# Three warm-up products, staging for all eight tiles, the token list inside the last shared product, and bias products of 128 rows in the gather's wait

## What was changed

- Three products of zeros at the start in place of seven.
- The staging buffer holds all eight tiles, so no tile waits for an earlier one to have left. Its space overlaps that of `hid`, so VectorE waits for the stores of the staged tiles ahead of the first `shared_hid`.
- ScalarE copies the router weights first of all; the block-diagonal matrix of tile 3 is filled by VectorE instead of ScalarE.
- The token list is split in two (`tok_done` 1 and 2) and stands between the two products of the last shared step; the transposes of the first half of the gates go with it, those of the second half stay behind it.
- The gates' transpose `gtp` and the biases `b3p` have 128 rows instead of 18, the rest zero, and the bias products read all 128. VectorE clears them.

```diff
-    WARM = 7
+    WARM = 3
-    ACT_TILES = (1, 3)
-    DVE_TILES = (0, 2, 4, 5, 6, 7)
+    ACT_TILES = (1,)
+    DVE_TILES = (0, 2, 3, 4, 5, 6, 7)
-    xstage = at(exp_reg, "xstage", [P, 4, T])
+    xstage = at(exp_reg, "xstage", [P, NT, T])
-    gt = at(small, "gt", [G, N])
+    gtp = at(small, "gtp", [P, N])
+    gt = gtp[0:G, :]
-    b3m = at(small, "b3m", [G, T])
+    b3p = at(small, "b3p", [P, T])
+    b3m = b3p[0:G, :]
 # gpsimd
             for n in range(lo, hi):
+                if n == 2:
+                    pool.wait_ge(tok_ok, 2)
                 if n < NB:
                     gather(n)
-                if n == AHEAD:
-                    pool.wait_ge(tok_ok, 2)
 # scalar
         def x_row(i):
-            if i % 2 == 0:
-                wait(act, xrow_out[i // 2 % 2], 16 * (i // 4))
             act.wait_ge(mixr_done, i + 1)
-            wait(act, mix_done, i - 3)
-            act.activation(xstage[:, i % 4, :].rearrange("p (k q) -> p k q", k=KC),
+            act.activation(xstage[:, i, :].rearrange("p (k q) -> p k q", k=KC),
...
+        act.wait_ge(router_in, 48)
+        act.activation(rwc[:, :, 0:E], rwraw[:, :, :], ACT.Copy).then_inc(rw_ok, 1)
         act.wait_ge(cond_in, 16)
...
             if i == 0:
-                act.wait_ge(router_in, 48)
-                act.activation(rwc[:, :, 0:E], rwraw[:, :, :], ACT.Copy).then_inc(rw_ok, 1)
                 act.wait_ge(s4_in, 64)
 # vector
-        dve.memset(b3m[:, :], 0.0).then_inc(b3z_ok, 1)
+        dve.memset(b3p[:, :], 0.0).then_inc(b3z_ok, 1)
...
+        dve.memset(gtp[:, :], 0.0).then_inc(gates_ok, 1)
...
         dve.wait_ge(b12_ok, 1)
+        for par in range(2):
+            dve.wait_ge(xrow_out[par], 16 * NT // 4)
         shared_hid(0)
...
         shared_hid(1)
-        shared_hid(2)
         dve.wait_ge(tok_done, 1)
         dve.tensor_scalar(tokx[:, :], bank[3][:, 0:NSLOT], float(N), None, ALU.add).then_inc(tok_ok, 1)
         dve.wait_ge(tok_ok, 1)
-        dve.scalar_tensor_tensor(dstx[:, :], tokx[:, :], float(K), bank[3][:, NSLOT:2 * NSLOT], ALU.mult, ALU.add)\
+        shared_hid(2)
+        dve.wait_ge(tok_done, 2)
+        dve.scalar_tensor_tensor(dstx[:, :], tokx[:, :], float(K), bank[2][:, 0:NSLOT], ALU.mult, ALU.add)\
             .then_inc(tok_ok, 1)
 # tensor
+        def token_list():
+
+            pe.wait_ge(silu_ok, 3)
+            for i in range(TH):
+                mm = pe.transpose(bank[4][0:G, i * P:(i + 1) * P], gates[:, :, i], ident[:, :])
+            mm.then_inc(gt_done, 1)
+            pe.wait_ge(b12_ok, 1)
+            for n in range(K * NT):
+                pe.wait_ge(hot_ok, K + n // NT + 1)
+                mm = pe.matmul(bank[3][:, 0:NSLOT], hotp[:, n, :], hotb[:, n, 0, :], start=(n == 0), stop=(n == K * NT - 1))
+            mm.then_inc(tok_done, 1)
+            for n in range(NT, K * NT):
+                mm = pe.matmul(bank[2][:, 0:NSLOT], hotp[:, n, :], hotb[:, n, 1, :], start=(n == NT), stop=(n == K * NT - 1))
+            mm.then_inc(tok_done, 1)
+
         def shared_products(u):
...
+                if n == 1 and u == 3:
+                    token_list()
...
         shared_products(2)
+        pe.wait_ge(gates_ok, 3)
         shared_products(3)
-
-        pe.wait_ge(gates_ok, 2)
         pe.wait_ge(silu_ok, 4)
-        for j in range(2):
-            for i in range(TH):
-                mm = pe.transpose(bank[4 + j][0:G, i * P:(i + 1) * P], gates[:, :, j * TH + i], ident[:, :])
-            mm.then_inc(gt_done, 1)
-
-        pe.wait_ge(b12_ok, 1)
...
-        mm.then_inc(tok_done, 1)
+        for i in range(TH, NT):
+            mm = pe.transpose(bank[5][0:G, i % TH * P:(i % TH + 1) * P], gates[:, :, i], ident[:, :])
+        mm.then_inc(gt_done, 1)
+        pe.wait_ge(l1_in, 16 * 7)
...
-            pe.matmul(bank[B3BANK[i % len(B3BANK)]][:, :], gt[:, i * P:(i + 1) * P], b3m[:, :], start=True, stop=True)\
+            pe.matmul(bank[B3BANK[i % len(B3BANK)]][:, :], gtp[:, i * P:(i + 1) * P], b3p[:, :], start=True, stop=True)\
                 .then_inc(b3_done, 1)
```

More of the change, by code:

```diff
@@ L125, in adaln_ffn_program @@
     warm = at(r, "warm", [P, T])
-    xstage = at(exp_reg, "xstage", [P, 4, T])
+    xstage = at(exp_reg, "xstage", [P, NT, T])
     r = [toep_at]
     ew = at(r, "ew", [P, RING, WCOLS])
-    assert r[0] >= exp_reg[0]
+    assert r[0] + 2 * SH * HALF * 4 >= exp_reg[0]
     exp_reg = list(r)
@@ L679, in x_row @@
                 act.dma_start(xrow[(i - 1) * P:(i + 1) * P, :].rearrange("(i p) t -> p i t", p=P),
-                              xstage[:, i % 4 - 1:i % 4 + 1, :]).then_inc(xrow_out[i // 2 % 2], 16)
+                              xstage[:, i - 1:i + 1, :]).then_inc(xrow_out[i // 2 % 2], 16)
         def ltr_copy(p):
@@ L745, in _, with gates_copy @@
         act.wait_ge(b12_ok, 1)
+        def gates_copy(j):
+            act.wait_ge(gt_done, j + 1)
+            act.activation(gt[:, j * HALF:(j + 1) * HALF], bank[4 + j][0:G, :], ACT.Copy).then_inc(gt_ok, 1)
         for u in range(4):
@@ L748, in _ @@
         for j in range(2):
-            act.wait_ge(gt_done, j + 1)
-            act.activation(gt[:, j * HALF:(j + 1) * HALF], bank[4 + j][0:G, :], ACT.Copy).then_inc(gt_ok, 1)
+            gates_copy(j)
         def x_copy(n):
@@ L1338, in transpose_mixed @@
             for k in range(KC):
-                mm = pe.transpose(bank[2 * (i % 3)][:, k * P:(k + 1) * P], xstage[:, i % 4, k * P:(k + 1) * P], ident[:, :])
+                mm = pe.transpose(bank[2 * (i % 3)][:, k * P:(k + 1) * P], xstage[:, i, k * P:(k + 1) * P], ident[:, :])
             mm.then_inc(mix_done, 1)
```

## The computation

```python
h = einsum('bct,bcd->bdt', x, W[cond])              # a 32x32 matrix per batch item
scores = softmax(h @ router_w + router_b) + router_bias
gate = top2 of the 16 experts, within the best 2 of 4 groups
y = sum_e gate[:, e] * (silu(h@ew1[e]+eb1[e]) * (h@ew2[e]+eb2[e]) @ ew3[e] + eb3[e])
z = silu(h@sw1+sb1) * (h@sw2+sb2) @ sw3 + sb3
x = x + y + z                                       # then x = x + layer 2 of x
```

## The kernel as it stood

| what | value |
|---|---|
| time, median of 3 (lowest to highest) | 371.08 us (370.57 to 374.64) |
| the profiled execution's own time | 369.3 us |
| its span in the trace | 367.5 us |
| TensorE busy | 337.1 us, 92% |
| VectorE, ScalarE, GpSimd busy | 184.3, 117.5, 102.7 us |
| mean granted clock of TensorE | 0.943 |
| share of TensorE in the chain of work that ended last | 69% |

### Profiler output for the unedited kernel

One profiled execution on the slowest core, in us unless ns is written; L12 is line 12 of the kernel. 1 busy time (PEld: TensorE's weight loads), 2 busy tenths in 40 slices (PEclk: granted clock), 3 DMA queues, 4 the chain that ended last, 5 costly groups with the idle time before them and its releaser, 6 DMA issues.

```text
span 367.5 us, 5442 instructions
## 1 busy us (share of the span) xinstructions
PE 337.1 (92%) x1923; PEld 248.0 (67%) x1923; DVE 184.3 (50%) x366; ACT 117.5 (32%) x203; POOL 102.7 (28%) x131
## 2 busy tenths in 40 slices
PE   8878898999999989999896599899998999999993
PEld 3356687459888778887765334458887877888872
DVE  2636893446848613364258617935420346542267
ACT  0655301013373214363102653572221334222110
POOL 2050000423666776774230000199600000000000
PEclk9998999559999999999999579999999999999997
DMA  6899910155767676999969986000000000110003
GB/s 209 278 340 404 383 45 0 29 192 193 220 194 238 208 243 186 320 361 395 398 248 339 333 307 223 0 3 0 0 2 0 0 3 0 64 52 0 1 2 114
DMA packets 32313, 59.94 MB, mean 163 GB/s; under 512 B 6680, under 2 KB 7548, under 8 KB 32286
## 3 DMA queue, kind: packets, MB, share of 16 engines
q1 hardware_dynamic: 25182, 48.89, 38.2%
q0 software_dynamic: 5056, 8.49, 6.9%
q10 hardware_dynamic: 2048, 2.21, 1.8%
HBM read 55.02 MB, written 12.40 MB: 183 GB/s over the span
## 4 chain that ended last, share of the span: by engine, by line
PE 69%; DVE 11%; DMA 7%; issue 7%; ACT 3%; POOL 3%; ACTq 0%; POOLq 0%; DVEq 0%; SPq 0%
PE bank L1503 13%; PE bank L408 10%; PE bank L410 10%; PE bank L409 10%; PE bank L1476 5%; PE bank L1487 4%; PE bank L1470 3%; PE bank L1569 3%; DMA xrow<-xstage 2%; DMA yg<-ytok 2%; PE bank L1325 2%; DMA xg<-xrow,tokx 1%; DVE acc L1200 1%; DVE upl L1220 1%; PE bank L1407 1%
## 5 line engine op out<-in xcount | busy, mean ns | idle before, releaser
L1503 PE MATMUL bank<-xt,ew 128*128 128x128 f32 x496 | 62.4, 280 | 2.0 <-issue 2.0
L1503 PEld LDWEIGHTS bank<-xt,ew 128*128 128x128 f32 x496 | 59.3, 196 | 4.3 <-issue 4.1
L595 POOL DMA_INDIRECT xg<-xrow,tokx x31 | 33.1, 1067 | 56.3 <-DVE dstx L1025 33.1
L602 POOL DMA_INDIRECT ytok<-yout,dstx x31 | 31.8, 1027 | 30.7 <-DVE yout L1136 21.5
L1284 DVE TENSOR_TENSOR sq<-rel 128x512 f32<-128x512 f32 x16 | 13.4, 837 | 43.3 <-ACT rel L846 43.3
L756 ACT ACTIVATE xt<-bank 128x512 f32<-128x512 f32 x31 | 18.5, 597 | 41.4 <-PE bank L1470 41.3
L1476 PE MATMUL bank<-ew,bhid 128*128 128x512 f32 x62 | 31.6, 595 | 0.0
L1470 PEld LDWEIGHTS bank<-ident,xg 128*128 128x128 f32 x124 | 15.8, 146 | 18.3 <-issue 14.2
L408 PE MATMUL bank<-dnh,sqh 128*128 128x512 f32 x64 | 25.2, 393 | 1.8 <-DVE sql L1292 1.6
L408 PE MATMUL bank<-ah,uph 128*128 128x512 f32 x64 | 25.1, 392 | 0.0
L410 PE MATMUL bank<-dnh,sql 128*128 128x512 f32 x64 | 24.9, 389 | 0.0
(11 more groups left out here) (299 smaller groups left out, 612.0 us busy)
## 6 DMA issues: line engine op xcount, KB each, us to landing
ew<-in_L_ffn_ew SPq DMA_DIRECT2D x51, 256.0 KB, 3.7
ew<-in_L_ffn_ew SPq DMA_DIRECT2D x21, 512.0 KB, 7.8
toep<-kpad SPq DMA_DIRECT2D x4, 1536.0 KB, 11.6
yg<-ytok SPq DMA_DIRECT2D x8, 512.0 KB, 4.6
acc<-in_x SPq DMA_DIRECT2D x4, 512.0 KB, 7.3
xrow<-xstage ACTq DMA_DIRECT2D x4, 512.0 KB, 7.5
upraw<-in_L_ffn_up_w SPq DMA_DIRECT2D x1, 2048.0 KB, 10.4
dnraw<-in_L_ffn_down_w SPq DMA_DIRECT2D x1, 2048.0 KB, 13.3
```

The lines of the kernel that those rows point to most:

```text
L595: pool.indirect_dma_start(xg[:, n % XGS, :], None, xrow, bass.IndirectOffsetOnAxis(ap=tokx[:, n:n + 1].bitcast(U32), axis=0), bounds_check ...
L602: pool.indirect_dma_start(ytok, bass.IndirectOffsetOnAxis(ap=dstx[:, n:n + 1].bitcast(U32), axis=0), yout[:, n % YOS, :], None, bounds_che ...
L1503: mm = pe.matmul(bank[2 + n % 2][:, w * P:(w + 1) * P], ew[:, ring(n), col + k * P:col + (k + 1) * P], xt[:, n % 2, k, :], start=(k == 0), ...
```

## Timing with the edit

Faster: a run takes 4.1% less time than it did.

The kernel after takes 356.53 us (354.72 to 358.41, 4 runs) against 370.98 us of the kernel before in the same comparison: ratio 0.959, with an interval of 0.951 to 0.967. The profiled execution took 356.69 us, its span is 354.8 us. In the first comparison of the experiments one run of the kernel before (375.86 us) was slow, at a lower granted clock, and counts in no ratio; without it that kernel took 370.85 us there.

A forecast was written before the change was run, and what follows sets the result against it. It took the chain through TensorE, the stores of staged tiles and VectorE's routing as the bound in the first 85 us. Savings of 1.7, 3.7, 8.1 and 0.5 us sum to 14 us: 357.0 us, range 352.0 to 363.5.

The forecast's parts named there:

- The clock in the gather's wait: Bias products, transposes, last two products and first expert block: 128 rows bring TensorE's clock up from 0.50, saving 8.1 us.
- The detail that the clock would be low for the first two products: Bias products: clock full after two of them at the latest, so six take 6.9 us, not 10.57.
- The padding costs no time of its own: Bias products: 128 rows counted at no extra cost, six taking 6.9 us, not 10.57.
- Staging for all tiles: Staging of tiles: ScalarE's 2.70 us wait for a store and the low clock behind it both go, saving 3.7 us.
- The start: Zero products: four removed save 3.5 us, but ScalarE's table load then waits for the router's weights, so 1.7 us.
- The token list: Ahead of the bias products: same products, gathers some 4 us sooner, which hides behind the bias products; 0.5 us.
- That a saving ahead passes on whole: First 85 us: a saving there should pass on whole, since TensorE is 92% busy behind it.
- The way to the other side: Three warm-up products let the clock fall before the tiles, 5 us lost; time 371 us or above; chance 0.01 for slower.
- The other half of that way: Bias products: the padded products don't lift the clock; with 5 us lost and 5 saved, 371 us or above.

## Afterwards

### Why the prediction was right

It named 357.0 us and a gain of 14 us; the medians say 356.53 us and 14.4 us. The main cause of the gain is the clock of TensorE in the wait for the first gathered blocks. Bias products that use 18 rows leave it at 1.2 GHz (granted clock 0.50), products padded with zeros to 128 rows keep it at 2.4 GHz (1.00). With 18 rows put back alone, the kernel after went from 356.53 to 365.23 us, 8.7 us; with the padding alone, the kernel before went from 370.85 to 363.23 us, 7.6 us. Either way that is more than half of the 14.4 us. The traces agree: the stretch from the first bias product to the first output product of the expert blocks took 24.4 and 23.2 us in the two kernels with 18 rows, 14.8 to 14.9 us in the five traces whose padded products began at full clock, and 17.6 us in the one where they began at 0.50.

- **The clock in the gather's wait, forecast as 8.1 us: right in mechanism and size.** The two runs give 8.7 and 7.6 us. In the profiled executions of the kernels before and after the stretch named above went from 24.4 us (64.22 to 88.61) to 14.9 us (59.38 to 74.32), which is 9.4 us. The detail that the clock would be low for the first two products missed: it was at 1.00 at the first one, as the last shared product, of 128 rows, had brought it back at 57 us. Where the stage did begin at 0.50, with the token list moved back behind the last shared product, it took 5.7 us to return, more than three products, and six padded products took 8.22 us instead of the 6.9 forecast. The Trainium skill ("TensorE: Matmul & The Clock Gate", section "What's actually happening") says that the default state is throttled and activity releases the throttle. The padded products agree; the 18-row products show that being busy is not by itself what holds it: with 18 rows put back, the clock fell from 1.00 to 0.50 near 60.2 us, 2.3 us into them, with TensorE busy 2.00 of each 2.00 us.
- **The padding costs no time of its own, which the prediction took for granted: right.** Four padded products took 3.69 us at full clock, 0.92 each with their waits for a free bank; an output product of the expert blocks took 0.86. With 18 rows put back, while the clock still stood at 1.00, the first 2.26 us held as many products (six of the halves that the trace counts) as the first 2.26 us with the padding; at the low clock six 18-row products took 10.57 us, 1.76 each. Fewer rows saved nothing. The Trainium skill ("TensorE: Matmul & The Clock Gate", section "Why this matters for your kernels") has a single product of 32 rows take the time of one of 128; with 18 rows these traces agree.
- **Staging for all tiles, forecast as 3.7 us: right in kind, somewhat too large.** With four slots put back alone the kernel took 359.36 us against 356.35 beside it, 3.0 us. ScalarE's waits for the stores came back with it (3.3 us), and so did a low clock behind them, as the forecast had it. That the waits alone bring the clock down there isn't shown: with seven warm-up products put back, and no wait for a store, it was low at that stage for some 6 us too.
- **The start, forecast as 1.7 us: the reasons were wrong.** The forecast had four products fewer shorten the start by 3.5 us (the traces: 3.0, 7.99 against 5.03 us), and cut that to 1.7 because ScalarE's table load would wait for the router's weights. The table load ran at 2.73 us, ahead of that wait, and is now hidden; ScalarE has four copies instead of eight to make for the block-diagonal matrices; and the first staged tile came 3.5 us earlier. Of these 3.5 us the warm-up accounts for 1.8: with seven products put back alone the tile came at 12.74 us instead of 10.95, and the kernel took 358.18 us, 1.65 us more. So 1.7 for the term came near the 1.65 by luck, for another reason than the one given, and the sum had no term for the other half of the 3.5 us: the table load and the copies, which weren't run alone.
- **The token list, forecast as 0.5 us: not settled.** Where the clock stayed up behind the list, the way from the rank products (which rank the tokens for the list) to the bias products was 0.5 us shorter with the list inside the last shared product (18.6 to 18.7 us in three traces against 19.1 in three). That the earlier gathers gain nothing more is right: the first one began 5.3 us ahead of the bias products instead of beside them, and the stretch behind, with padded products, took 14.9 us either way. But in both profiled executions of the kernel after the clock fell right behind the list, and the way was 20.3 us, 1.7 more. The forecast had no such dip. The median with the list put back is 359.28 us, in an interval that overlaps that of the kernel after.
- **That a saving ahead passes on whole: not quite, in the profiled executions.** The lead was 14.3 us at the first output product of the expert blocks and 12.7 at the end. Near the end of these blocks TensorE stood still for 2.3 us, and its clock fell behind that; so it did in every trace of a kernel with some part of the change, and not in that of the kernel before.
- **The way to the other side**, that fewer warm-up products let the clock fall ahead of the tiles, took place in one profiled execution of the five with three warm-up products (granted clock 0.65 from 12 to 16 us, in the kernel with the list put back), where the rank products came at 41.15 instead of 39.1 to 39.4 us: it cost some 2 us, not five. The other half of that way, that the padded products don't lift the clock, did not happen.

The parts undone one at a time (18 rows, four slots, seven warm-up products, the list behind the last shared product) add up to 8.7 + 3.0 + 1.65 + 2.75 = 16.1 us, more than 14.4. The dips of the clock come and go between traces, all but the first of the four ratios have an interval that overlaps that of the kernel after, and three of the four differences are between times of two comparisons. That the total came within half a microsecond of 357.0 is in part luck: the gains of the start and of the bias stage were larger than forecast in the traces, and the dips that the forecast did not have took some of it back.

### What to carry to other kernels

Look at the granted clock beside the busy share: a stretch in which TensorE is busy without a gap at clock 0.50 is no bound of the work, and it can be worth more than any wait in the list. Where small products (few rows of contraction) fill a waiting time ahead of large ones, clear the operands to 128 rows once and multiply all of them; here that cost a memset that delayed nothing and no time on TensorE, and gave 7.6 us by itself. A wait for a transfer in the middle of dense work can cost more than its length: with four staging slots, behind 3.3 us of waits for stores, the clock was low for some ten microseconds, and the rank products came 4.9 us later. Before a dip of the clock is put down to one cause, look for it in the other traces: some came without the wait that seemed to explain them.

### What the runs showed of the hardware

- With operands of 18 rows the clock fell from 1.00 to 0.50 some 2.3 us after the first of them (57.94, near 60.2), without idle time, and came back only some 5 us into the first expert blocks (begun at 71.87 us, clock 1.00 from 77.3). With zeros in 110 of the 128 rows it stayed at 1.00. So rows of zeros kept the clock here.
- Whether the clock falls at a given weak stretch differs between executions and between kernels with the same work there: behind the token list it fell in the kernel before, in both profiled executions of the kernel after and with the list put back; it did not with the padding alone, with 18 rows, with seven warm-up products or with four slots. Why is open. Behind the pause near the end of the expert blocks it fell in all seven traces of kernels with some part of the change (pauses of 1.9 to 3.7 us) and not in the kernel before (2.0 us), so the length of the pause does not decide it. A dip behind the token list cost 1.7 us, one that lay in the bias products 2.8, which is as much as the smaller parts of this change.
- ScalarE's table load was issued ahead of the wait of the instruction that it serves (2.73 us, the copy at 9.40 us) in the kernel after, while in the kernel before it began at 11.47 us, behind the wait for the products it copies. With the copy of the router weights first in ScalarE's program, the 1.28 us of the load lay in time that ScalarE waited anyway. No run changed this alone.
